# The order of two products and two sums on VectorE in linear attention

## The edit

In each turn the sum of group 1 now stands right behind its product, ahead of the product of group 0 and of the wait for TensorE before it; the sum of group 0 follows its own product. The operations, their number, shapes and buffers are the same.

```diff
                 ve.wait_ge(qk_made, t + 1)
                 qk_product(s, 1, mine)
                 product1 = after(1)(1)
+                qk_sum(s, 1, mine, product1)
+                after(1)
                 if t >= 1:
                     ve.wait_ge(num_done, 2 * t - 1)
                 qk_product(s, 0, other)
                 product0 = after(1)(1)
-                qk_sum(s, 1, mine, product1)
-                after(1)
                 qk_sum(s, 0, other, product0)
                 sum0 = after(1)(1)
                 ve.wait_ge(v_chain, sum0)
```

## What the kernel has to compute

```python
q = jax.nn.elu(q) + 1.0
k = jax.nn.elu(k) + 1.0
kv = jnp.einsum('bhnd,bhne->bnde', k, v)
qkv = jnp.einsum('bhnd,bnde->bhne', q, kv)
k_sum = k.sum(axis=1)
qk = jnp.einsum('bhnd,bnd->bhn', q, k_sum)
attn = qkv / qk[..., None]
```

## Where the time went without the edit

| | us |
|---|---|
| median of 3 runs | 469.14 |
| lowest and highest | 465.72, 470.16 |
| profiled execution, its own time | 468.19 |
| its span in the profile | 466.2 |
| VectorE busy | 350.6 (75%) |
| TensorE busy | 431.3 (93%) |
| query-key products (L982), 20 | 44.9, 2289 ns each |
| query-key sums (L987), 20 | 44.7, 2278 ns each |

### One profiled run, no edit

How to read it: one execution, slowest core, us unless ns; L and a number is a source line. 1 busy time by engine, 2 the same in 40 slices (tenths; PEclk the granted TensorE clock), 3 DMA queues, 4 the chain that set the end, 5 groups by cost and what they waited for, 6 DMA issues and landing times.

```text
span 466.2 us, 10763 instructions
## 1 busy us (share of the span) xinstructions
PE 431.3 (93%) x4022; PEld 384.1 (82%) x4022; DVE 350.6 (75%) x629; ACT 264.0 (57%) x669; POOL 198.4 (43%) x228
## 2 busy tenths in 40 slices
PE   6998899999999989999979998999999999999990
PEld 3667688988898878887758798999999999999980
DVE  3399999999999996017996885888777777766620
ACT  2775576897789864556410055455666556555620
POOL 1359556868654212220000621955445444444422
PEclk9799999999999999999998999999999999999996
DMA  8912464000000000000000189888888888897411
GB/s 273 327 53 67 162 281 181 13 13 1 11 13 11 1 13 13 13 23 9 0 0 1 30 265 362 302 312 300 288 303 323 314 315 303 299 312 286 114 20 14
DMA packets 18057, 69.27 MB, mean 149 GB/s; under 512 B 4356, under 2 KB 10990, under 8 KB 13542
## 3 DMA queue, kind: packets, MB, share of 16 engines
q1 hardware_dynamic: 11974, 61.01, 35.4%
q0 software_dynamic: 4608, 5.41, 5.7%
q10 hardware_dynamic: 1440, 2.37, 1.4%
HBM read 63.42 MB, written 5.33 MB: 147 GB/s over the span
## 4 chain that ended last, share of the span: by engine, by line
PE 47%; issue 8%; DVE 7%; POOL 3%; DMA 3%; ACT 2%; POOLq 0%; ACTq 0%; DVEq 0%
PE bank L1605 19%; PE bank L1616 13%; PE bank L1402 4%; DMA wex_s<-in_wex 3%; PE bank L1512 3%; PE bank L1373 2%; DVE wproj_s L1108 2%; DVE scratch L1125 2%; PE bank L1627 1%; POOL rstd L478 1%; PE bank L1360 1%; PE bank L1583 1%; PE bank L1387 1%; DVE late L1177 1%; POOL out_rows L580 1%
## 5 line engine op out<-in xcount | busy, mean ns | idle before, releaser
L580 POOL DMA_INDIRECT out_rows<-scratch,slot_s x32 | 52.0, 1625 | 85.6 <-DMA out_rows<-scratch,slot_s 63.8
L1616 PE MATMUL bank<-scratch,wex_s 128*128 128x148 f32 x512 | 77.7, 295 | 0.5 <-DVE scratch L1217 0.5
L569 POOL DMA_INDIRECT xg<-token_rows,slot_g x32 | 41.3, 1292 | 72.2 <-DVE slot_g L1190 63.3
L1616 PEld LDWEIGHTS bank<-scratch,wex_s 128*128 128x128 f32 x512 | 67.6, 190 | 1.0 <-DVE scratch L1217 1.0
L883 ACT ACTIVATE scratch<-bank 128x296 f32<-128x296 f32 x64 | 26.7, 417 | 66.6 <-PE bank L1605 65.5
L1605 PE MATMUL bank<-scratch,wfc_s 128*128 128x148 f16 x512 | 52.6, 227 | 0.3 <-DVE wproj_s L1108 0.3
L1605 PE MATMUL bank<-scratch,wsh_s 128*128 128x148 f16 x512 | 52.7, 227 | 0.0
L1605 PE MATMUL bank<-scratch,wproj_s 128*128 128x148 f16 x256 | 50.6, 227 | 0.0
L1108 DVE SCALAR_TENSOR_TENSOR wproj_s<-wex_s,wfc_s 128x512 f16<-128x512 f32 x64 | 40.4, 683 | 12.1 <-ACT wfc_s L866 12.1
L1217 DVE SCALAR_TENSOR_TENSOR scratch<-bank,scratch 128x296 f32<-128x296 f32 x64 | 29.5, 461 | 26.5 <-ACT scratch L883 26.3
L982 DVE TENSOR_TENSOR scratch<-qk 128x2048 f32<-128x2048 f32 x20 | 44.9, 2289 | 0.1
(11 more groups left out here) (196 smaller groups left out, 956.2 us busy)
## 6 DMA issues: line engine op xcount, KB each, us to landing
wex_s<-in_wex SPq DMA_DIRECT2D x16, 2048.0 KB, 8.0
wex_s<-in_wex SPq DMA_DIRECT2D x16, 1024.0 KB, 8.3
patch_s<-in_patches SPq DMA_DIRECT2D x5, 384.0 KB, 3.1
token_rows<-y_s SPq DMA_DIRECT2D x10, 128.0 KB, 1.7
out_rows<-h_all SPq DMA_DIRECT2D x5, 256.0 KB, 6.7
wex_s<-in_wfc SPq DMA_DIRECT2D x1, 1024.0 KB, 5.4
wproj_s<-in_wproj SPq DMA_DIRECT2D x1, 1024.0 KB, 7.4
wsh_s<-in_wsh SPq DMA_DIRECT2D x1, 1024.0 KB, 6.7
```

Source lines behind the costliest of these rows:

```text
L569: gp.indirect_dma_start(xg[b][:], None, rows, bass.IndirectOffsetOnAxis(slot_g[b][:], 0))\
L580: gp.indirect_dma_start(out, bass.IndirectOffsetOnAxis(slot_s[b][:], 0), eo[b], None, compute_op=ALU.add).then_inc(scattered, 16)
L1616: last = pe.matmul(ps_down[k][:, 0:C], wex_s[s.par][:, lo:lo + P], hexT[:, m, :], start=(m == 0), stop=(m == MC - 1))
```

## A guess before measuring

The prediction took VectorE to bound the attention stage: two newly dependent hand-overs, 0.24 us a turn, over nine turns give 9 x 0.24 = 2.2 us, so 469.1 + 2.2 = 471.3 us, range 468.0 to 473.8 us.

## Measured

New time over old: 1.0113, so slower.

The changed kernel takes 473.45 us (median of 12 runs, 472.52 to 474.35), the kernel before 467.87 us (12 runs, 465.72 to 470.16): ratio 1.0113, 95% interval 1.0092 to 1.0134. It is slower by 5.6 us.

What follows compares the result with a forecast made beforehand.

Steps and rivals of the forecast that it cites:

- Two junctions a turn, at 0.12 us each: VectorE's attention turns: both sums now also wait on their direct predecessor, each such hand-over costing 0.12 us, 0.24 us a turn.
- junctions of about 0.27 us: VectorE's attention turns: the size each newly dependent hand-over would need for more than 1% slower; chance 0.09.
- VectorE has no slack, so all of it delays the stage: Attention stage: VectorE's passes stand back to back, so added time delays it and later stages unshortened, 2.2 us.
- The last turn's added time hides, and only turns 0 to 8 count: Last attention turn: its late product ends at 181.75, TensorE takes it up at 184.40; so 9 x 0.24 = 2.2 us.
- The ways to a faster end: a better moment for GpSimd and TensorE, or a shorter sum right behind its product: Attention stage: later product helps other engines, or sums under 2.28 us; 0.1 us off each gives 469.3 us; over 1% faster 0.03.
- The wait for TensorE's transposes costs nothing: VectorE's attention turns: this wait, now behind a sum, costs nothing before the change and frees nothing by moving.

## Looking back

### Why the prediction was off by more than half of the effect

The forecast was 471.3 us, +2.2 us, with a range up to 473.8 us; measured were 473.45 us and +5.6 us. The time lies in the range and the direction was right, but the likeliest time was 2.15 us short, and slower by over 1%, which came about by the median (its interval begins at 0.92%), had been given a chance of 0.09.

That the time lies in the range is in part luck. The forecast started from 469.1 us, the median of three runs; with twelve runs the kernel before takes 467.87 us, 1.3 us less. That start made up for more than a third of a miss of 3.4 us in the effect, and the range had been widened by the spread of those three runs, not by anything that GpSimd or the clock might do.

**The main cause.** VectorE works in ten turns, 0 to 9, a tile of tokens in each. Per turn it now does product, sum, product, sum in place of product, product, sum, sum. The product reads two tensors from SBUF, the sum one. GpSimd's subtraction of 128x256 values, which TensorE's MLP waits for, comes 5.2 to 5.3 us into the last turn. There a sum was running before, and the subtraction took 0.67 us; now a product is running, and it ends only 0.54 us behind that product's end, after 2.07 us. TensorE had done 0.40 us of matmuls in the 3.4 us before, its granted clock fell from 1.00 to 0.50, and its next 44 matmuls took 4.26 us in place of 2.63. With the new order in the last turn alone, which adds no work, the kernel took 471.03 us against 467.94, ratio 1.0068 (1.0049 to 1.0087), and its trace shows both: subtraction 2.14 us, matmuls 4.19 us.

The Trainium skill, "SBUF — State Buffer", section "Who interferes with whom", states that a VectorE instruction with two SBUF inputs contends with a GpSimd instruction that reads SBUF, and that VectorE's reduction never does on this chip. The trace agrees: 0.67 us beside a sum, up to 2.14 us beside a product. Which pass it falls beside is what the runs changed; none of them changed the number of inputs alone.

Point by point:

- *Two junctions a turn, at 0.12 us each.* Right. A junction is the hand-over from one VectorE operation to the next; it costs more where the next one waits for the result of the one before. The two products and two sums stretched by 0.23 us (8.92 to 9.15 us), and a turn takes 15.78 us (106.22 to 122.00) where it took 15.53 (104.92 to 120.45). With the old order and two needless waits of VectorE for its own operations, the kernel took 470.12 us against 467.94, ratio 1.0048 (1.0024 to 1.0072). The forecast let slower by over 1% come only from junctions of about 0.27 us (its own terms, 1% of 469.1 us over 18 junctions, give 0.26); the junctions were 0.12 us, and the 1% came another way.
- *VectorE has no slack, so all of it delays the stage.* Only nearly. VectorE had none, but TensorE took up turn 8's last product with v only 0.80 us behind its end. In the run with the two waits TensorE caught up, and 0.63 us of VectorE's 2.84 us vanished. In the changed kernel it did not: turn 8's last product was still taken up 0.87 us behind its end (169.37 against 168.50). In turns 5 to 8 of it the subtraction took 0.88 to 1.07 us, which is the likely reason; that was not tried alone.
- *The last turn's added time hides, and only turns 0 to 8 count.* This is the step that failed: the last turn was put at nothing. The last turn's 0.24 us of VectorE did hide, but its order cost 3.0 us by way of another engine: 1.4 us on the subtraction and 1.63 us on the matmuls at the lower clock. The forecast asked only when VectorE's results are ready. It did not ask which kind of VectorE operation runs while GpSimd works, though its own chain of waits named that subtraction, at 172.27, as the piece that TensorE's tail hangs on.
- *The ways to a faster end: a better moment for GpSimd and TensorE, or a shorter sum right behind its product.* The first is the thing to look at, with the wrong sign. The sums did not get shorter: 2.29 us each.
- *The wait for TensorE's transposes costs nothing.* Right: no wait of VectorE for them shows.

The sum, between the first query-key product and the routing, where the traces differ by 5.91 us: 2.1 us of junctions in nine turns (eight at 0.25 and 0.09 net in turn 0); 0.73 us more of VectorE's wait for ScalarE's exponential at the end of turn 3 (1.03 against 0.30); 0.07 us more up to the subtraction; 1.4 us and 1.6 us in the last turn. That wait follows another collision, in turn 2: the subtraction took 1.87 us, TensorE waited 1.28 us for it, and ScalarE's exponential stood at 88.82 in place of 87.77. The order of events is in the trace; it was not tried alone, but with the old order and the two needless waits, where no subtraction of these was held up, VectorE did not wait for the exponential at all. What the junctions would cost with no collision is an estimate: the 2.84 us by which the two waits delayed the last turn, x 0.25/0.33 for the shorter turn, less the 0.63 us that TensorE takes up, is 1.5 us. By it the collisions with what they set off are worth some 4.4 us of 5.9.

The way to the routing grew by 5.9 us and the medians by 5.6. Behind it nothing changed: 254.01 us from the reciprocal of the routing's sums to the end before, 254.05 us after.

### What to carry to other kernels

A reordering on one engine has two prices: what it does to that engine's own junctions, and which of its operations now runs beside the short operations of another engine. Take the chain of waits, look up what VectorE is doing at each GpSimd piece in it, and move a two-input pass off that moment; here the old order, two products and then two sums, kept one-input work beside the subtraction. Where TensorE waits twice in a short while, count the clock as well: a held-up 0.67 us operation cost 1.4 us, and the matmuls behind it another 1.6 us.

### What the runs showed of the hardware

The hold-up goes both ways. In turn 0 of the changed kernel VectorE's scaling, 0.42 us in most turns, came while two subtractions of GpSimd were running, and took 2.22 us (timelines of GpSimd and of VectorE):

```profile
32.72 4.41 POOL L513 TENSOR_TENSOR wfc_s<-wex_s,wfc_s 128x1024 f16<-128x1024 f32 x2 [2.49 <-ACT wex_s L700]
```

```profile
32.91 2.22 DVE L993 TENSOR_TENSOR qkt<-qkt,rden 128x256 f32<-128x256 f32 x1
```

In turn 0 this was no new loss: in the kernel before the two subtractions fell beside the two products with v instead, which took 4.03 and 4.23 us there, and take 4.03 and 2.28 us in the changed kernel. The turn grew by only 0.09 us.

A wait of VectorE for its own last operation isn't free, even if what it waits for is in program order ahead of it: the two needless waits made a turn 0.33 us longer (15.86 against 15.53). The Trainium skill, "VectorE: DVE Perf Modes", section "The DRAIN you can't avoid", reports eight copies with a semaphore after each as fast as with one at the end; for these passes over 2048 values the measurement differs, and it decides.

The Trainium skill, "TensorE: Matmul & The Clock Gate", section "What's actually happening", says that the array's clock is set by how busy TensorE has lately been. The trace agrees: with 0.40 us of matmuls in the two waits the clock fell to 0.50, and with 1.46 us of useless ones added it stayed at 1.00. In the kernel before it also stayed, with 1.50 and 0.35 us of waiting. One wait of 1.28 us, in turn 2 of the changed kernel, left the 44 matmuls behind it at 2.63 us. No run here tells how much more it would have borne.
